# A graph network's projection stage: x1 turned by transposes and added on VectorE

## The diff under test

x1 no longer enters `mul_ps`. TensorE turns it by four plain transposes into a PSUM tile of its own (`xT_ps`), two pipeline steps earlier; ScalarE copies that to SBUF (`xT`), reordering the columns; VectorE forms `y` as product plus bias plus `xT` in one operation, in place of ScalarE's bias pass. `oT_ps` goes from two buffers to one. The x1 load is released by the transposes, not by the product.

```diff
     picks, oT = ph.sb2("picks", [P, JN, PN]), ph.sb2("oT", [P, GROUP_N])
+    xT = ph.sb2("xT", [P, GROUP_N], n=U)
     den, inv = ph.sb("den", [P, JN, HEADS]), ph.sb("inv", [P, JN, HEADS])
-    sum_ps, oT_ps, mul_ps = ph.ps2("sum_ps", [P, JN, 256]), ph.ps2("oT_ps", [P, GROUP_N]), ph.ps2("mul_ps", [P, GROUP_N])
+    sum_ps, oT_ps, mul_ps = ph.ps2("sum_ps", [P, JN, 256]), ph.ps("oT_ps", [P, GROUP_N]), ph.ps2("mul_ps", [P, GROUP_N])
+    xT_ps = ph.ps("xT_ps", [P, JN, PN])
     x_in, gathered, stored = ph.sem2("x_in", U), ph.sem2("gathered", U), ph.sem2("stored", U)
     pace_in = ph.sem("pace_in")
     pace, pick_set, merged, den_set, inv_set, o_set, turned, copied, mul, y_set, counted = (
         ph.sem(n) for n in ("pace", "pick_set", "merged", "den_set", "inv_set", "o_set", "turned", "copied", "mul", "y_set",
                             "counted"))
+    x_turned, x_copied = ph.sem("x_turned"), ph.sem("x_copied")
     with nc.Block() as block:
         @block.sync
         def _(sp):
...
         def _(pool):
             def body(at):
                 if s := at(0):
-                    pool.wait_ge(mul, after(s, U))
+                    pool.wait_ge(x_turned, after(s, U))
                     pool.sem_inc(pace_in, 1)
                     last = isinstance(s.k, int) and s.k == GROUPS - 1
                     parts = PN if last else P
...
 
         @block.vector
         def _(dve):
-            start(dve, (pick_set, den_set, inv_set, o_set, counted))
+            start(dve, (pick_set, den_set, inv_set, o_set, counted, y_set))
 
             def body(at):
                 if s := at(3):
...
                     last.then_inc(o_set, 1)
                 if s := at(1):
                     pick_rows(nc, c, dve, s, picks, merged, pick_set)
-                if s := at(7):
+                if s := at(6):
+                    dve.wait_ge(stored[s.h], vacated(s))
+                    dve.wait_ge(mul, after(s))
+                    dve.wait_ge(x_copied, after(s))
+                    nc.vector.scalar_tensor_tensor(y[s.h][:, :], slot(mul_ps, s)[:, :], c.col[:, 0:1], xT[s.h][:, :], ALU.add, ALU.add)\
+                        .then_inc(y_set, 1)
                     dve.wait_ge(y_set, after(s))
                     nc.vector.bn_stats(c.stats[:, bass.ds(s.k * 6, 6)], y[s.h][:, :]).then_inc(counted, 1)
-            timeline(dve, FULL, True, 8, body)
+            timeline(dve, FULL, True, 7, body)
 
         @block.tensor
         def _(pe):
-            start(pe, (merged, turned, mul))
+            start(pe, (merged, turned, mul, x_turned))
 
             def body(at):
                 if s := at(4):
                     pe.wait_ge(o_set, after(s))
-                    pe.wait_ge(copied, after(s, 2))
-                    turn(nc, c, slot(oT_ps, s), o[s.h], s).then_inc(turned, 1)
+                    pe.wait_ge(copied, after(s, 1))
+                    turn(nc, c, oT_ps, o[s.h], s).then_inc(turned, 1)
                 if s := at(2):
                     pe.wait_ge(o_set, after(s, 2))
                     merge_rows(nc, pe, s, picks, ag, CNT, slot(sum_ps, s), pick_set, gathered, merged)
+                if s := at(3):
+                    pe.wait_ge(x_copied, after(s, 1))
+                    pe.wait_ge(x_in[s.h], landed(s, 1))
+                    for j in range(JN):
+                        last = nc.tensor.transpose(xT_ps[:, j, :], xb[s.h][0:PN, j, :], c.ident[0:PN, 0:PN])
+                    last.then_inc(x_turned, 1)
                 if s := at(5):
                     pe.wait_ge(y_set, after(s, 2))
                     pe.wait_ge(copied, after(s))
-                    nc.tensor.matmul(slot(mul_ps, s)[:, :], c.wo[:, :], slot(oT, s)[:, :], start=True, stop=False)
-                    pe.wait_ge(x_in[s.h], landed(s, 1))
-                    for j in range(JN):
-
-                        last = nc.tensor.matmul(slot(mul_ps, s)[:, :].rearrange("f (p j) -> f j p", j=JN)[:, j, :], xb[s.h][0:PN, j, :],
-                                                c.ident[0:PN, 0:PN], start=False, stop=j == JN - 1)
-                    last.then_inc(mul, 1)
+                    nc.tensor.matmul(slot(mul_ps, s)[:, :], c.wo[:, :], slot(oT, s)[:, :], start=True, stop=True).then_inc(mul, 1)
             timeline(pe, FULL, True, 6, body)
 
         @block.scalar
         def _(act):
-            start(act, (copied, y_set))
-
-            def body(at):
-                if s := at(6):
-                    act.wait_ge(stored[s.h], vacated(s))
-                    act.wait_ge(counted, after(s, U))
-                    act.wait_ge(mul, after(s))
-                    nc.scalar.activation(y[s.h][:, :], slot(mul_ps, s)[:, :], ACT.Identity, bias=c.col[:, 0:1]).then_inc(y_set, 1)
+            start(act, (copied, x_copied))
+
+            def body(at):
                 if s := at(4):
                     act.wait_ge(mul, after(s, 2))
                     act.wait_ge(turned, after(s))
-                    nc.scalar.copy(slot(oT, s)[:, :], slot(oT_ps, s)[:, :]).then_inc(copied, 1)
-            timeline(act, FULL, True, 7, body)
+                    nc.scalar.copy(slot(oT, s)[:, :], oT_ps[:, :]).then_inc(copied, 1)
+                if s := at(3):
+                    act.wait_ge(y_set, after(s, U))
+                    act.wait_ge(x_turned, after(s))
+                    nc.scalar.copy(xT[s.h][:, :].rearrange("f (p j) -> f j p", j=JN), xT_ps[:, :, :]).then_inc(x_copied, 1)
+            timeline(act, FULL, True, 5, body)
     ph.close()
 
 
```

## The computation

```python
h_in1 = x                                        # x1 in the kernel
h = _graph_attention(x, edge_index, Wq, Wk, Wv)  # summed per node
h = h @ Wo + bo
h = h_in1 + h
h = _batch_norm(h, g1, be1)
```

## Where the time went without the edit

| what | value |
|---|---|
| median of 3 runs | 4058.47 us (4050.08 to 4061.54) |
| profiled execution, its own time | 4048.74 us |
| its span in the trace | 4047.1 us |
| busy share of the span: TensorE, VectorE, ScalarE | 79%, 68%, 49% |
| `y` of the projection: first and last start | 3150.6 and 3481.4 us |
| steady stretch 3180 to 3450 us, busy: TensorE, VectorE, ScalarE | 250.89, 206.62, 91.21 us of 270 |
| same stretch: granted TensorE clock, DMA share | 1.00, 0.83 |
| TensorE, four transposes of `o` a group (L1133) | 59.5 us for 400 |
| VectorE, `o` from sums on 128 columns (L1517) | 283 ns mean, 400 times |

### One profiled run, no edit

How to read it: one execution, slowest core, us unless ns; L and a number is a source line. 1 busy time by engine, 2 the same in 40 slices (tenths; PEclk the granted TensorE clock), 3 DMA queues, 4 the chain that set the end, 5 groups by cost and what they waited for, 6 DMA issues and landing times. The chain is left out here.

```text
span 4047.1 us, 88006 instructions
## 1 busy us (share of the span) xinstructions
PE 3210.6 (79%) x15737; PEld 2284.6 (56%) x15761; DVE 2748.1 (68%) x10593; ACT 1978.8 (49%) x5168; POOL 1815.4 (45%) x2001
## 2 busy tenths in 40 slices
PE   1899997999899997888855555555554999899899
PEld 1555555888555555877744444444443777544476
DVE  5899996888799996777733333333333777677677
ACT  0566664666566665888842222222222333343388
POOL 0777772222577773222227777777775111000000
PEclk8999998999999998999977666667666999999999
DMA  1455555777333335888842222222222788544499
GB/s 30 92 102 103 103 103 134 223 223 224 96 103 103 103 103 162 263 258 256 261 141 78 78 79 79 78 78 79 79 79 70 224 234 234 169 153 153 149 376 363
DMA packets 601895, 608.60 MB, mean 150 GB/s; under 512 B 89856, under 2 KB 462853, under 8 KB 601830
## 3 DMA queue, kind: packets, MB, share of 16 engines
q1 hardware_dynamic: 518662, 398.91, 31.6%
q0 software_dynamic: 83168, 208.99, 20.5%
HBM read 371.00 MB, written 237.16 MB: 150 GB/s over the span
## 5 line engine op out<-in xcount | busy, mean ns | idle before, releaser
L881 PE MATMUL conv_mul_ps<-bases,conv_xT 128*128 128x512 f32 x1584 | 832.5, 608 | 28.2 <-DVE conv_val L812 18.4
L914 PEld LDWEIGHTS conv_sum_ps<-conv_val,conv_same 128*128 128x128 f32 x1584 | 300.0, 190 | 378.6 <-issue 369.2
L1087 PE MATMUL att_xT_ps<-ident,att_xg 128*128 128x128 f32 x396 | 104.5, 416 | 479.9 <-DMA att_xg<-x,att_src 479.9
L782 POOL DMA_INDIRECT conv_xg<-in_x,conv_src x396 | 398.0, 1005 | 156.7 <-issue 116.0
L855 ACT ACTIVATE conv_part<-conv_mul_ps,conv_coe 128x128 f32<-128x128 f32 x792 | 293.7, 371 | 346.4 <-PE conv_mul_ps L881 275.4
L812 DVE SCALAR_TENSOR_TENSOR conv_part<-conv_mul_ps,conv_coe,conv_part 127x128 f32<-127x128 f32 x1584 | 443.7, 340 | 21.7 <-ACT conv_part L855 18.3
L1031 DVE COPY att_val<-att_ex 127x16 f32<-127x16 f32 x198 | 37.0, 187 | 610.9 <-ACT att_val L924 605.2
L990 POOL DMA_INDIRECT att_xg<-x,att_src x396 | 396.6, 1002 | 120.7 <-issue 120.1
L990 POOL DMA_INDIRECT att_qg<-q,att_dsti x396 | 373.7, 944 | 167.9 <-issue 118.6
L782 POOL DMA_INDIRECT conv_xg<-h,conv_src x396 | 381.5, 963 | 144.8 <-issue 112.7
L1087 PEld LDWEIGHTS att_xT_ps<-ident,att_xg 128*128 128x128 f32 x396 | 68.1, 209 | 517.6 <-issue 401.3
(11 more groups left out here) (285 smaller groups left out, 7373.2 us busy)
## 6 DMA issues: line engine op xcount, KB each, us to landing
node_ag<-sums SPq DMA_DIRECT2D x400, 68.5 KB
proj_ag<-att SPq DMA_DIRECT2D x400, 68.0 KB
sums<-conv_out SPq DMA_DIRECT2D x396, 68.5 KB
att<-att_out SPq DMA_DIRECT2D x396, 68.0 KB
h<-node_hs SPq DMA_DIRECT2D x100, 256.0 KB, 2.2
node_ht<-h POOLq DMA_DIRECT2D x100, 256.0 KB
node_ag<-sums SPq DMA_DIRECT2D x400, 64.0 KB, 2.8
q<-node_qs SPq DMA_DIRECT2D x100, 256.0 KB, 4.3
```

The costliest lines, as they stand in the source:

```text
L782: pool.indirect_dma_start(out=xg[s.h][:, u, :], out_offset=None, in_=nodes, in_offset=bass.IndirectOffsetOnAxis(ap=src4[s.h][:, u:u + 1], ...
L881: nc.tensor.matmul(mul_ps[u][:, :, :].rearrange("p b d -> p (b d)"), slot(xT, s)[:, u, :], basis, start=True, stop=True).then_inc(mul, 1)
L914: nc.tensor.matmul(sum_ps[:, u, 0:width], same[s.h][:, u, :], slot(val, s)[:, u, :], start=True, stop=True)\
L1087: last = nc.tensor.transpose(xT_ps[:, v, :], xg[s.h][:, v, :], c.ident[:, :])
```

## Timing with the edit

Run time stayed within half a per cent, up by 0.2%.

The changed kernel takes 4061.35 us (median of 20 runs, 4056.83 to 4071.49) against 4053.71 us before (20 runs, 4045.29 to 4061.54): the ratio is 1.002, 95% interval 1.0014 to 1.0027. It is slower by about 7.6 us.

A forecast was written before the change was run, and what follows sets the result against it. VectorE was to take over the projection's pace from TensorE at 3.40 us a group: 0.06 us times 100 groups is plus 6 us, late loads 4 us more, so 4068 us, 4055 to 4098 us in 8 of 10 cases.

The forecast's parts named there:

- The price of the new addition: Projection, VectorE: the added operation at 500 columns, estimated at 0.74 us from rows at 128 and 512 columns.
- The dear case: Slow side: if the feed-forward sum's 1108 ns come from operands, not strided output, 3.75 us a group, about 4100 us.
- VectorE's chain of 3.40 us: Projection: VectorE's 2.63 us a group plus 0.77 us for the addition, 0.06 us above the old mean.
- the wait of the statistics for the addition: VectorE, projection: the addition's 0.74 us becomes 0.77 us with this wait.
- the 2.00 to 2.09 us: VectorE, projection, before the change: time from its group's first instruction to the statistics.
- Four microseconds for late loads: Projection: loads late now and then cost 4 us more, as TensorE's slack makes up the rest.
- the 43.1 us read before the change: Projection: TensorE's idle time over the stage for the `att` windows, read as late loads.
- the old mean of 3.34 us a group: Projection before the change: 100 groups in about 331 us, 3.34 us each.
- TensorE sets the pace, slowed by late loads: Projection before the change: VectorE begins a group every 3.08 us, after 0.41 us of waiting for TensorE's sums.
- TensorE's need falls by 0.46 us a group: Projection: TensorE loses the identity product (105.4 us over the stage) and gains four transposes a group.
- The way to the other side: Faster rival: late loads hidden, addition overlaps neighbours; 3.2 us a group, stage gives back 14 us, 4045 us.

## Afterwards

### Why the prediction was right, and where its steps were not

The prediction was 4068 us, 9.5 us above the 4058.47 us known then, slower because VectorE would take over from TensorE. Over 20 runs each the kernels took 4053.71 us before and 4061.35 us after. The measured loss is 7.6 us, or 0.2%, and **the main cause is the one forecast: `y` formed on VectorE. With that part alone put into the kernel before, the identity product kept, the time was 4064.43 us against 4054.08 us, and a group took 3.507 us, as in the full change (3.508 us).**

**The price of the new addition: right.** It was estimated at 0.74 us from the 340 ns of 128 columns and the 692 ns of an in-place addition of 512; it took 729 ns. The two rows by themselves give 0.92 ns for each further column and 0.68 us; the estimate went by 1.06 ns, which these rows do not show and which came nearer. The dear case, the feed-forward's 1108 ns, was put down to that operation's strided output. The addition here, with its output in order, does not pay it; that the stride is what costs on VectorE was not tested by itself.

**VectorE's chain of 3.40 us: under-sized.** In the loop it is 3.508 us. The term that was off is the wait of the statistics for the addition: 0.77 us were allowed, 0.88 us measured, and this is the whole difference. (That `o` follows the reciprocal's start by 0.39 or 0.48 us is already in the 2.00 to 2.09 us that the prediction read before the change.) In the groups outside the loop, where steps are written out, the same chain took 3.34 to 3.35 us and the statistics began 0.76 us after the addition. With the picks placed between addition and statistics, the addition held VectorE for 0.64 us and the loss was gone (4051.01 us).

**Four microseconds for late loads: wrong.** After the change TensorE does not wait for one load in the steady stretch; its slack hides them all. Nor were the 43.1 us read before the change all late loads: 20.7 us were one wait for the stage's first load. A third error: the new pace of the loop was set against the old mean of 3.34 us a group, which includes the quick last groups. Loop against loop it is 3.508 against 3.407 us, and 0.101 us times 88 groups gives 8.9 us. The chain was forecast 0.11 us a group too short, some 9.5 us over the loop; the 4 us for loads and the low old mean (0.067 us a group, some 6 us) made the loss too large by about as much. The total was good by luck as far as these errors cancel.

**"TensorE sets the pace, slowed by late loads": half of it.** TensorE's own chain was read rightly: with the store of `y` issued by ScalarE the kernel before took 3.086 us a group and TensorE was busy without a break. But the late loads were no chance delays. SyncE issues four window loads, reads four indices and issues the store for each group, one after the other. Its trace shows no pause of more than 0.12 us from 3180 to 3420 us and no wait, and this takes 3.41 us a group, longer than TensorE's chain of 3.086 us. So the kernel before already ran at SyncE's pace, 3.407 us a group, with TensorE catching up in between. That is where the expected gain went: TensorE's relief, with `y` left on ScalarE and x1 left out of it, took 4050.91 us against 4054.08 us, no measurable gain. It was not the bytes, for with the load of x1 cut to a quarter these two kernels (relieved, and as before) still took 4051.91 and 4053.81 us. With the store moved off SyncE the same relief gave 33.1 us (3995.49 against 4028.58 us). The forecast that TensorE's need falls by 0.46 us a group was right: with the store on ScalarE TensorE begins the merging of undisturbed groups every 3.08 us with the identity product and every 2.63 us with the transposes.

The Trainium skill, on the page "Perfetto Trace Analysis", section "What 'DMA-bound' means", lists the issuing engine's sequencer, its track solid with DMA slices, as a limit apart from the DMA engines themselves. The trace agrees in part: with TensorE relieved and `y` left on ScalarE the DMA share was 0.79, and 0.61 with the load of x1 cut besides, so SyncE was the limit and not the DMA engines, but its issues fill only about 2.2 of the 3.41 us of a group, and register work and the reads of indices the rest.

**The way to the other side**, loads hidden and the addition overlapping so that a group takes 3.2 us, had its first half right. The second half came within reach only with the picks in between (3.22 and 3.30 us), and then SyncE's floor took it back to 3.381 us.

### What to carry to other kernels

When an engine waits now and then for a load, look at the engine that issues it before counting the wait as chance: lay its issues, its reads of indices and its stores end to end, and compare the sum with the period. Here such a floor, 3.41 us a group just above TensorE's 3.09, made the relief of TensorE worthless, while the work added on VectorE cost time as soon as its chain, 3.51 us, passed the floor. And an operation whose result the same engine reads next can cost more than its duration: the addition of 0.73 us held VectorE for 0.88 us, and for 0.64 us with another operation in between.

### What the runs showed of the hardware

ScalarE's copy of 128x500 float32 from PSUM to SBUF took 1056 ns when it wrote every fourth column, and 576 ns in order. The Trainium skill, on the page "SBUF — State Buffer", section "Door 1: The DMA port swizzle", gives SBUF lines of 16 bytes and a penalty for each access that goes to a new line; the copy wrote at 16-byte steps, and the measured 1.8 times agrees with a penalty, for which the page gives no size.

In the loop of four groups, whose waits and addresses come from registers, the statistics began 0.88 us after the addition; in the steps written out, 0.76 us. The addition itself took the same time. The trace shows what stands in the gap: in each of the 88 groups of the loop, and in none outside it, VectorE runs a register instruction of 65 to 69 ns for the statistics, and it begins only after the addition has ended (in one group the addition ends at 3165.08 us, the register instruction begins at 3165.12 us and the statistics begin at 3165.23 us). No run took it away.

```profile
L1533 DVEq FUSED_REGOPS  x88: 65/69/69, 3165.1 to 3470.5; - x88
```

On SyncE, four window loads with row numbers from registers took 1.9 us to issue, a store 0.36 us. On ScalarE the store's issue took 0.34 us, and no kernel became measurably longer by it (4062.63 against 4061.35 us in the changed one, where nothing was to be gained).
